# Rows and results of the expert tiles in rings of eight, the destination kept as a whole number, one step of each tile a slot later, and a table's steps placed elsewhere

## Chip, core and metric

One core of one Trainium2 chip runs the whole program. The metric is device time in microseconds (us) of one execution, lower is better. The engines are PE (TensorE), DVE (VectorE), ACT (ScalarE), POOL (GpSimd) and SP (SyncE, which only issues DMAs); each works through its own list of instructions in order, and semaphores tie them together.

## What is computed

Two layers over 32 batches of 128 tokens, 128 wide. The first is attention with 16 heads of 8, a bias of 32 x 16 x 128 x 128 and a key mask, then a 512-wide feed-forward part; the second normalises, picks two of eight experts for each token, and adds the experts' results, weighted by gates:

```python
probs = jax.nn.softmax(h_flat @ router_w, axis=-1)
gates, idx = jax.lax.top_k(probs, TOPK)            # TOPK = 2
gates = gates / gates.sum(-1, keepdims=True)
...
hid = jax.nn.relu(jnp.einsum('nd,edf->nef', h_flat, exp_w1) + exp_b1)   # 8 experts, 128 -> 512
eout = jnp.einsum('nef,efd->ned', hid, exp_w2) + exp_b2                 # 512 -> 128
y = jnp.einsum('ned,ne->nd', eout, combine)
return x + y.reshape(x.shape)
```

## The kernel before

**Batch slots.** The program is written out flat. `all_slots` runs slots -4 to 37; in a slot every engine works on several batches at once, each at another stage (batch b begins its scores in slot b and is routed in slots b+5 to b+7). Each engine's order within a slot is fixed by hand. In routing, a token's row (its 128 values, its destination in the result as column 136, its gate as column 137) is scattered by POOL into `rows_scr` in HBM (L604), sorted by expert.

**Tiles.** The sorted rows are worked on in 78 tiles of 128: 55 for batches 0 to 23 and 23 for batches 24 to 31. Before the first tile can load, DVE must have worked out a table (`table_pads`, then `table_runs`, `table_experts`, `table_rows`: 13 short steps, each waiting for the one before) and SP must have padded the experts' regions (`pad_rows`, L491, which needs only `table_pads`). A tile n passes through tile slots:

- SP, slot n-3: `load_rows` (L508) brings its rows into `rows_in`, a ring of four.
- DVE, slot n-1: `fetch_expert` reads the expert's number from the table (L1096) and copies that expert's weights into `w_now` (L1102), a ring of four.
- PE, slot n: transposes the rows (L1419); ACT copies them out (`h_mt`, L741). DVE, slot n: copies destination and gate out of the rows (`dest_i` L1130 and `gate_m` L1131, rings of four); the copy waits until the scatter of tile n-4 has landed (`y_out`).
- PE, slot n+1: the first product (L1410); ACT applies bias and ReLU (L747). PE, slot n+2: the second product (L1427).
- DVE, slot n+2: adds the bias (`y_b`, L1122); ACT, slot n+2: multiplies by the gate (`y_g`, L755, ring of four). POOL, slot n+3: scatters the result into `y_scr` (L614).

The first 20 tile slots are woven into the last batch slots: `tile_in_drain` puts four of them into each of the slots 33 to 37, at places 0 to 3 ("hooks") within the slot. The rest follow in `other_tiles`. Near the end SP loads the results back in pieces of 256 KB (`load_piece`, L519), DVE adds them to the residual (L1112), and SP stores them (L526). PE and ACT names that come up below: L1467, L1490, L1497, L1513 and L1544 are PE's steps of a batch (second normalisation's transpose, attention output's transpose, first product of the feed-forward part, third normalisation's transpose, second product); L1171, L1241 and L1250 are the DVE steps `ctx_n`, `z_3` and `act_1` that feed three of them.

Of the kernel before, what the change touches and what calls it, by code (L numbers as in the profile page):

```python
# [25 lines left out]
P = 128  # L26
# [38 lines left out]
PIECE_SLOT = TILES_AT[1] + 6  # L65
# [112 lines left out]
def other_tiles(tile_slot, after=None):  # L178

    for s in range(EARLY, TILES + 4):  # L180
        tile_slot(Slot(0, s))
        if after and s in after:
            after[s]()
# [6 lines left out]
def ring_turns(r, tiles):  # L190

    return len(range(r, tiles, 4))


def build(nc, a, out):
    ctx = ExitStack()
    with ctx:
# [58 lines left out]
        rows_in = sb("rows_in", [P, 4, ROW])  # L256
        dest_i = sb("dest_i", [P, 4], I32)
        gate_m = sb("gate_m", [P, 4])
# [3 lines left out]
        y_g = sb("y_g", [P, 4, P])  # L262
# [48 lines left out]
        def bank(name):  # L311
# [47 lines left out]
        rows_loaded = [sem(f"rows_loaded{r}") for r in range(4)]  # L359
        (mp_t, mp_up, mp_dn, ma_ht, ma_relu, ma_y, mv_meta, mv_w, mv_y) = (  # L360
            sem(n) for n in ("mp_t", "mp_up", "mp_dn", "ma_ht", "ma_relu", "ma_y", "mv_meta", "mv_w", "mv_y"))
        y_out = [sem(f"y_out{r}") for r in range(4)]
# [14 lines left out]
        def _(sp):  # L377
# [122 lines left out]
            def load_rows(n):  # L500
                if n.v in TILES_AT:
                    half_ready(TILES_AT.index(n.v))
                wait(sp, mp_t, n.v - 3)
                settle(sp, n)
                wait(sp, mv_meta, n.v - 3)
                settle(sp, n)
                first = sp.value_load(tab[0:1, 1, bass.ds(n.v, 1)], min_val=0, max_val=ROWS_AT[HALVES] - P)
                sp.dma_start(rows_in[:, n.ring(4)], rows_scr[bass.ds(first, P), :]).then_inc(rows_loaded[n.ring(4)], 16)  # L508

            def load_piece(i):  # L510
# [3 lines left out]
                if i in (0, EARLY_PIECES):  # L514
                    for r in range(4):
                        sp.wait_ge(y_out[r], 16 * ring_turns(r, TILES if i else TILES_AT[1]))
# [26 lines left out]
            for s in range(TILES + 4):  # L543
# [10 lines left out]
        def _(pool):  # L554
# [26 lines left out]
            step(nc.gpsimd.memset(zero_row[:, DEST:DEST + 1], float(NOWHERE)), 14)  # L581
# [112 lines left out]
        def _(act):  # L694
# [41 lines left out]
            def tile_slot(s):  # L736
# [13 lines left out]
                n = s.tile(2)  # L750
                if n:

                    act.wait_ge(mv_y, n.v + 1)
                    wait(act, y_out[n.ring(4)], 16 * n.turn(4))
                    nc.scalar.activation(y_g[:, n.ring(4)], y_b[:, n.ring(2)], ACT.Copy,  # L755
                                         scale=gate_m[:, n.ring(4):n.ring(4) + 1]).then_inc(ma_y, 1)

            def slot(s):
# [6 lines left out]
                if n:  # L765
# [3 lines left out]
                    nc.scalar.activation(row[:, n.ring(4), :, DEST], dest_tab[:, n.v, :], ACT.Copy).then_inc(a_dest, 1)  # L769
# [92 lines left out]
        def _(dve):  # L862
# [252 lines left out]
            def tile_slot(s):  # L1115
                if s.tile(-1):
                    fetch_expert(s.tile(-1))
                n = s.tile(2)
# [17 lines left out]
            def slot(s):  # L1136
# [463 lines left out]
```

## Time and profile before

| | |
|---|---|
| median of 3 runs | 611.01 us (610.28 to 612.81) |
| the profiled execution | 612.89 us, of which the span in the profile 610.9 us |
| batch slots alone | 0 to about 389.6 us |
| slot 32, then slots 33 to 37 with 20 tile slots | 389.6 to 404.5, then to about 470 us |
| the other 58 tile slots | to about 600 us |
| last loads, additions, stores | to 610.9 us |

Busy shares of the span are averages over stages that are limited by different engines, so they say little by themselves; the stages have to be read one at a time, and in each the wait that ends last.

### The profile page before, as it was taken

Reading aid. Unit: us, or ns where it says so; the run is one execution under the profiler, and the core shown is the slowest. Engines: PE = TensorE matmul, PEld = TensorE weight load, DVE = VectorE, ACT = ScalarE, POOL = GpSimd, SP = SyncE. Lnnn points to the kernel's source line nnn. Section 1 sums busy time; section 2 is a strip of 40 time slices with the busy share of each in tenths; the row PEclk is TensorE's granted clock in tenths of the full one; section 3 lists DMA queues with packets and bytes.
Section 4 is the critical chain, followed back from the end, with each engine's and each line's share of the span. In section 5 each row is a group of like instructions: output and inputs, shape, how many; then the busy total and the mean of one; then the engine's idle time right before and its main releaser. Section 6 shows DMA issues by size and latency. Waiting matters only on the chain.

```text
span 610.9 us, 16073 instructions
## 1 busy us (share of the span) xinstructions
PE 505.9 (83%) x4414; PEld 410.9 (67%) x4414; DVE 457.2 (75%) x2551; ACT 357.1 (58%) x1010; POOL 384.1 (63%) x459
## 2 busy tenths in 40 slices
PE   0637998889988988988998999577789799999881
PEld 0424666667766766766766666467778799999880
DVE  5365698899899999899999899965546555555762
ACT  1416556556656656656656655335657687878771
POOL 6125467578787787787787787725556555555441
PEclk9999899999999999999999999879989999999996
DMA  8588999979878879878868971111112232223653
GB/s 213 158 209 202 234 291 241 295 220 247 192 217 209 193 203 232 192 210 225 207 167 218 230 174 50 42 48 38 54 48 66 61 97 76 66 55 104 191 168 106
DMA packets 153648, 98.54 MB, mean 161 GB/s; under 512 B 13544, under 2 KB 146107, under 8 KB 153560
## 3 DMA queue, kind: packets, MB, share of 16 engines
q1 hardware_dynamic: 149016, 88.79, 57.0%
q0 software_dynamic: 4544, 8.73, 4.1%
q8 instruction: 36, 0.59, 0.4%
q14 instruction: 52, 0.43, 0.2%
HBM read 68.76 MB, written 29.64 MB: 161 GB/s over the span
## 4 chain that ended last, share of the span: by engine, by line
PE 27%; DVE 23%; DMA 14%; issue 12%; POOL 8%; ACT 5%; DVEq 2%; SPq 2%; POOLq 0%; ACTq 0%
DMA y_scr<-y_g,dest_i 9%; PE t_ps L1387 4%; DVE score L971 4%; PE c_ps L1397 4%; DMA k_st<-part_scr 3%; POOL y_scr L614 3%; POOL score L587 3%; PE s_ps L1410 3%; PE m L1497 3%; PE s_ps L1373 2%; PE s_ps L1377 2%; DVE hot_b L1198 2%; DVEq L1096 2%; PE m L1544 1%; PE t_ps L1427 1%
## 5 line engine op out<-in xcount | busy, mean ns | idle before, releaser
L971 DVE CUSTOM_DVE_ANT_0 score<-s_ps,score 128x128 f32<-128x128 f32 x512 | 132.3, 278 | 37.2 <-PE s_ps L1377 36.7
L587 POOL TENSOR_TENSOR score<-score,top 128x512 f32<-128x512 f32 x128 | 132.5, 1036 | 15.5 <-DVE top L971 14.8
L614 POOL DMA_INDIRECT y_scr<-y_g,dest_i x78 | 86.1, 1104 | 72.6 <-ACT y_g L755 47.8
L1410 PE MATMUL s_ps<-h_mt,score 128*128 128x128 f32 x624 | 87.0, 284 | 14.2 <-ACT h_mt L741 14.2
L734 ACT ACTIVATE prob<-t_ps 128x512 f32<-128x512 f32 x128 | 75.8, 592 | 25.6 <-PE t_ps L1387 25.3
L1410 PEld LDWEIGHTS s_ps<-h_mt,score 128*128 128x128 f32 x624 | 78.1, 196 | 17.8 <-ACT h_mt L741 17.7
L747 ACT ACTIVATE hid<-s_ps,score 128x128 f32<-128x128 f32 x312 | 88.7, 374 | 0.3 <-PE s_ps L1410 0.2
L1387 PE MATMUL t_ps<-ident_r,score 128*128 128x128 f32 x512 | 84.0, 287 | 1.1 <-DVE gamma L945 1.1
L1102 DVE COPY score<-w_e 128x1156 f32 x78 | 60.3, 774 | 30.9 <-issue 27.0
L604 POOL DMA_INDIRECT rows_scr<-row,slot_i x64 | 65.0, 1015 | 17.8 <-issue 15.3
L1387 PEld LDWEIGHTS t_ps<-ident_r,score 128*128 128x128 f32 x512 | 55.6, 142 | 21.1 <-issue 19.2
L645 POOL TENSOR_TENSOR rs<-mv,m_half 128x1 f32<-128x1 f32 x32 | 18.1, 564 | 80.3 <-DVE mv L997 80.3
L1397 PE MATMUL c_ps<-prob,v_pad 128*32 128x128 f32 x1024 | 55.2, 288 | 6.6 <-ACT prob L734 5.7
L1373 PE MATMUL s_ps<-mask_b,ident_b 128*128 128x512 bf16 x128 | 50.3, 393 | 11.8 <-issue 8.5
L1377 PE MATMUL s_ps<-k_st,q_st 128*128 128x256 bf16 x256 | 50.4, 280 | 0.0
L755 ACT ACTIVATE y_g<-y_b,gate_m 128x128 f32<-128x128 f32 x78 | 31.8, 407 | 30.5 <-DVE y_b L1122 30.1
L1427 PE MATMUL t_ps<-score,hid 128*128 128x128 f32 x312 | 43.3, 284 | 0.0
L1427 PE MATMUL c_ps<-score,hid 128*128 128x128 f32 x312 | 41.6, 276 | 0.3 <-ACT hid L747 0.3
L971 DVE DVE_READ_ACCUMULATOR2_ANT top<- 128x1 f32 x512 | 41.4, 81 | 0.0
L1427 PEld LDWEIGHTS t_ps<-score,hid 128*128 128x128 f32 x312 | 39.6, 199 | 0.0
L1397 PEld LDWEIGHTS c_ps<-prob,v_pad 128*32 128x32 f32 x1024 | 20.4, 108 | 27.0 <-ACT prob L734 10.4
L1427 PEld LDWEIGHTS c_ps<-score,hid 128*128 128x128 f32 x312 | 37.9, 192 | 0.6 <-ACT hid L747 0.5
(194 smaller groups left out, 1114.2 us busy)
## 6 DMA issues: line engine op xcount, KB each, us to landing
score<-in_bias_dram SPq DMA_DIRECT2D x64, 512.0 KB, 6.0
part_scr<-qk_p SPq DMA_DIRECT2D x64, 192.0 KB, 3.7
q_st<-part_scr SPq DMA_DIRECT2D x16, 512.0 KB
k_st<-part_scr SPq DMA_DIRECT2D x32, 256.0 KB
rows_in<-rows_scr SPq DMA_DIRECT2D x78, 69.0 KB
part_scr<-qk_p SPq DMA_DIRECT2D x32, 128.0 KB, 3.0
w_e<-in_exp_w_dram SPq DMA_DIRECT2D x16, 256.0 KB, 4.2
k_st<-y_scr SPq DMA_DIRECT2D x16, 256.0 KB, 3.4
```

What stands on the lines that cost most here:

```text
L587: nc.gpsimd.tensor_tensor(sl, sl, top[:, n.ring(2), 4 * c:4 * c + 4].unsqueeze(2).broadcast_to((P, 4, P)), ALU.subtract).then_inc(g_sub, 1)
L604: nc.gpsimd.indirect_dma_start(rows_scr[:, :], bass.IndirectOffsetOnAxis(ap=slot_i[:, n.ring(4), k:k + 1], axis=0), row[:, n.ring(4), k, : ...
L614: nc.gpsimd.indirect_dma_start(y_scr[:, :], bass.IndirectOffsetOnAxis(ap=dest_i[:, n.ring(4):n.ring(4) + 1], axis=0), y_g[:, n.ring(4)], N ...
L734: nc.scalar.activation(prob[:, c % 2], t_ps[c % 2][:, :], ACT.Exp).then_inc(a_exp, 1)
L747: ins = nc.scalar.activation(hid[:, n.ring(2), c], s_ps[n.ring(2)][:, c * P:(c + 1) * P], ACT.Relu, bias=w_now[n.ring(4)][:, X_B1 + c:X_B1 ...
L971: ins = nc.vector.tensor_tensor_reduce(score[:, n.ring(4), h, :], s_ps[c % 2][:, k * P:(k + 1) * P], score[:, n.ring(4), h, :], 1.0, -3.4e ...
L1373: mm(ps[:, :], ident_b[:], mask_b[:, j_r, b].unsqueeze(1).broadcast_to((P, 4, P)), start=True, stop=False, skip_group_check=True)
L1377: ins = mm(ps[:, k * 2 * P:(k + 1) * 2 * P], q_st[:, j_r, pr, b * P:(b + 1) * P], k_st[:, j_r, :, pr, b * P:(b + 1) * P], start=False, sto ...
L1387: ins = pe.transpose(t_ps[c % 2][:, k * P:(k + 1) * P], score[:, n.ring(4), 4 * c + k, :], ident[:])
L1397: ins = mm(c_ps[VC * k:VC * (k + 1), c * P:(c + 1) * P], v_pad[:, n.ring(4), 4 * c + k, :], prob[:, c % 2, k * P:(k + 1) * P], start=True, ...
L1410: ins = mm(s_ps[n.ring(2)][:, c * P:(c + 1) * P], w_now[n.ring(4)][:, X_W1 + c * P:X_W1 + (c + 1) * P], h_mt[:, n.ring(2)], start=True, st ...
L1427: ins = mm(d_m[n.ring(2)][:, 0:P], hid[:, n.ring(2), c], w_now[n.ring(4)][:, X_W2 + c * P:X_W2 + (c + 1) * P], start=(c == 0), stop=(c == ...
```

## The change

- `rows_in` and `y_g` become rings of eight, with eight semaphores each for loads and scatters. SP now waits, before it loads the rows of tile n, for the scatter of tile n-8, and no longer for DVE's copies.
- DVE's copies `dest_i` and `gate_m` are gone. ACT writes the destination into the row as an integer, so POOL's scatter takes its offsets and ACT its gate straight from `rows_in`.
- `y_b` of tile n is made in DVE's slot n+3, ahead of the expert's copy there; `y_g` in ACT's slot n+3; the scatter in POOL's slot n+4. Pieces begin one slot later.
- DVE's hooks 0, 1 and 2 move to later places in a batch slot: behind `ctx_n` and the top-8, behind `z_3`, and behind the counting of positions.
- The first table: `table_pads` one batch slot earlier (30 for 31), `table_runs` behind `z_3` of slot 32 rather than ahead of `ctx_n`, the rest behind the residual's addition.

```diff
-PIECE_SLOT = TILES_AT[1] + 6
+PIECE_SLOT = TILES_AT[1] + 7
...
             def load_rows(n):
                 if n.v in TILES_AT:
                     half_ready(TILES_AT.index(n.v))
+                r, turn = n.v % 8, n.v // 8
                 wait(sp, mp_t, n.v - 3)
-                settle(sp, n)
-                wait(sp, mv_meta, n.v - 3)
-                settle(sp, n)
+                wait(sp, y_out[r], 16 * turn)
...
             def tile_slot(s):
-                n = s.tile(3)
+                n = s.tile(4)
...
                     nc.gpsimd.indirect_dma_start(
-                        y_scr[:, :], bass.IndirectOffsetOnAxis(ap=dest_i[:, n.ring(4):n.ring(4) + 1], axis=0),
+                        y_scr[:, :], bass.IndirectOffsetOnAxis(ap=rows_in[:, r, DEST:DEST + 1].bitcast(I32), axis=0),
...
-                    nc.scalar.activation(y_g[:, n.ring(4)], y_b[:, n.ring(2)], ACT.Copy,
-                                         scale=gate_m[:, n.ring(4):n.ring(4) + 1]).then_inc(ma_y, 1)
+                    nc.scalar.activation(y_g[:, r], y_b[:, n.ring(2)], ACT.Copy,
+                                         scale=rows_in[:, r, GATE:GATE + 1]).then_inc(ma_y, 1)
...
             def tile_slot(s):
-                if s.tile(-1):
-                    fetch_expert(s.tile(-1))
-                n = s.tile(2)
+                n = s.tile(3)
                 if n:
                     dve.wait_ge(mp_dn, n.v + 1)
                     wait(dve, ma_y, n.v - 1)
                     nc.vector.tensor_tensor(y_b[:, n.ring(2)], d_m[n.ring(2)][:, 0:P],
                                             w_now[n.ring(4)][:, X_B2:EXPERT], ALU.add).then_inc(mv_y, 1)
-                n = s.tile(0)
-                if n:
-
-                    r = n.ring(4)
-                    dve.wait_ge(rows_loaded[r], 16 * (n.turn(4) + 1))
-                    wait(dve, y_out[r], 16 * n.turn(4))
-                    nc.vector.tensor_copy(dest_i[:, r:r + 1], rows_in[:, r, DEST:DEST + 1])
-                    nc.vector.tensor_copy(gate_m[:, r:r + 1], rows_in[:, r, GATE:GATE + 1]).then_inc(mv_meta, 1)
+                if s.tile(-1):
+                    fetch_expert(s.tile(-1))
...
-                if s.b == NB - 1:
+                if s.b == NB - 2:
                     table_pads(0)
```

DVE's instructions in batch slot 32 of the kernel before, from the gates of a batch (`row<-gate`) to the gelu product (`act`); `run`, `past`, `first_f` and `tab` are the table:

```order
L1048 TENSOR_SCALAR row<-gate 128x1 x2
L1068 SCALAR_TENSOR_TENSOR run<-count,base_e 1x8
...
L1089 TENSOR_TENSOR first_f<-first_f,first_t 1x55
L1090 TENSOR_SCALAR tab<-first_f,count 1x55
L1168 RECIPROCAL r_den<-m 128x16
L1171 TENSOR_TENSOR ctx_n<-m,r_den 128x128
...
L1241 TENSOR_SCALAR z<-resid,mv,rs 128x128
L1250 SCALAR_TENSOR_TENSOR act<-up_t,m 128x512
```

The same place of the changed kernel:

```order
L1046 TENSOR_SCALAR row<-gate 128x1 x2
L1152 RECIPROCAL r_den<-m 128x16
L1155 TENSOR_TENSOR ctx_n<-m,r_den 128x128
...
L1226 TENSOR_SCALAR z<-resid,mv,rs 128x128
L1066 SCALAR_TENSOR_TENSOR run<-count,base_e 1x8
...
L1237 SCALAR_TENSOR_TENSOR act<-up_t,m 128x512
L1253 TENSOR_TENSOR resid<-m,resid 128x128
L1077 TENSOR_TENSOR past<-run,iota_t 1x385
...
L1088 TENSOR_SCALAR tab<-first_f,count 1x55
L1264 TENSOR_TENSOR m<-m,count 128x8
```

The ten rows of the table no longer stand ahead of `ctx_n`; four of them stand ahead of the gelu product and six behind the residual's addition.

DVE in the pure tile slots of the kernel before, one tile slot and the beginning of the next (L1096 reads the expert's number from the table, `score<-w_e` is the copy of the weights):

```order
L1096 TENSOR_LOAD tab
L1096 ISA x2
L1102 ISA
L1102 COPY score<-w_e 128x1156
L1122 TENSOR_TENSOR y_b<-t_ps,score 128x128
L1130 CAST dest_i<-rows_in 128x1
L1131 COPY gate_m<-rows_in 128x1
```

And of the changed kernel:

```order
L1118 TENSOR_TENSOR y_b<-t_ps,score 128x128
L1094 TENSOR_LOAD tab
L1094 ISA x2
L1100 ISA
L1100 COPY score<-w_e 128x1156
```

The two small copies are gone, and the addition, now of the tile before, stands ahead of the table's read. PE's list has the same instructions in the same order in both kernels.

## Rows read from the trace of the kernel before

**Rows 1.** The profiler's page: the span.

```profile
span 610.9 us, 16073 instructions
```

**Rows 2.** Stretches: length, busy us (instructions) per engine, clock, DMA share, GB/s.

```profile
389.60:404.50 14.90, 8.02 (x71) 6.02 (x72) 10.81 (x43) 4.84 (x13) 6.83 (x9) 0.77 0.18 54
404.50:470.10 65.60, 53.17 (x397) 50.44 (x397) 37.77 (x182) 37.40 (x140) 36.60 (x36) 0.90 0.18 51
470.10:485.00 14.90, 11.13 (x89) 10.16 (x89) 9.13 (x39) 9.12 (x35) 7.42 (x8) 1.00 0.19 55
485.00:560.00 75.00, 72.50 (x635) 71.22 (x634) 43.97 (x149) 61.00 (x224) 40.88 (x38) 1.00 0.26 72
560.00:600.00 40.00, 32.51 (x276) 31.16 (x275) 23.61 (x75) 26.85 (x98) 18.42 (x19) 1.00 0.58 163
```

**Rows 3.** Waits over the whole span: us in total, times, longest.

```profile
DVE score L1102 <- issue: 27.0, 48, 1.0
DVE dest_i L1130 <- DMA y_scr<-y_g,dest_i: 25.1, 29, 2.3
```

**Rows 4.** PE in order of time: start, us, count, idle before and its releaser.

```profile
382.37 1.05 PE L1497 MATMUL m<-h,w 128*128 128x128 f32 x8
...
396.72 0.47 PE L1490 MATMUL m<-ident_r,ctx_n 128*128 128x128 f32 x1 [5.65 <-DVE ctx_n L1171]
...
397.42 1.91 PE L1497 MATMUL m<-h,w 128*128 128x128 f32 x8
...
407.95 0.48 PE L1490 MATMUL m<-ident_r,ctx_n 128*128 128x128 f32 x1 [2.24 <-DVE ctx_n L1171]
```

**Rows 5.** DVE in order of time, slots 31 and 32.

```profile
388.72 0.87 DVE L1064 CAST pad_i<-count 1x8 int32<-1x8 f32 x1
...
390.97 0.14 DVE L1068 SCALAR_TENSOR_TENSOR run<-count,base_e 1x8 f32<-1x8 f32 x1
...
395.81 0.24 DVE L1090 TENSOR_SCALAR tab<-first_f,count 1x55 int32<-1x55 f32 x1
...
399.99 0.69 DVE L1250 SCALAR_TENSOR_TENSOR act<-up_t,m 128x512 f32<-128x512 f32 x1 [1.99 <-ACT up_t L819]
```

**Rows 6.** SP's DMA issues, merged: start, us from first to last, count.

```profile
390.62 8.51 SPq L491 DMA_DIRECT2D rows_scr<-zero_row  x8
402.57 66.84 SPq L508 DMA_DIRECT2D rows_in<-rows_scr  x23
```

**Rows 7.** DVE in order of time, slots 33 and 36.

```profile
415.44 0.29 DVE L1122 TENSOR_TENSOR y_b<-t_ps,score 128x128 f32<-128x128 f32 x1 [3.58 <-PE t_ps L1427]
...
449.85 0.15 DVE L1130 CAST dest_i<-rows_in 128x1 int32<-128x1 f32 x1 [1.11 <-DMA y_scr<-y_g,dest_i]
```

**Rows 8.** PE in order of time, slots 35 and 36.

```profile
440.07 0.33 PE L1513 MATMUL m<-ident_r,z 128*128 128x128 f32 x1 [2.46 <-DVE z L1241]
...
453.64 1.31 PE L1410 MATMUL s_ps<-h_mt,score 128*128 128x128 f32 x8 [2.56 <-ACT h_mt L741]
```

**Rows 9.** PE in order of time: the transposes of tiles 20, 63, 64 and 77.

```profile
469.14 0.27 PE L1419 MATMUL t_ps<-ident_r,rows_in 128*128 128x128 f32 x1
...
560.38 0.27 PE L1419 MATMUL t_ps<-ident_r,rows_in 128*128 128x128 f32 x1
...
562.27 0.27 PE L1419 MATMUL t_ps<-ident_r,rows_in 128*128 128x128 f32 x1
...
593.30 0.27 PE L1419 MATMUL t_ps<-ident_r,rows_in 128*128 128x128 f32 x1
```

**Rows 10.** POOL, groups by line from 485 to 560 us: busy, mean ns, idle before.

```profile
L614 POOL DMA_INDIRECT y_scr<-y_g,dest_i x38 | 41.5, 1092 | 34.6 <-ACT y_g L755 21.5 <-issue 13.1
```

**Rows 11.** The chain that ended last: two landings of a scatter.

```profile
502.88 2.60 DMA y_scr<-y_g,dest_i
...
578.66 4.30 DMA y_scr<-y_g,dest_i
```

**Rows 12.** DMA issues: count, KB each, us to landing (median).

```profile
rows_scr<-zero_row SPq DMA_DIRECT2D x16, 69.0 KB, 1.7
```

More of the change, by code:

```diff
@@ L178, in other_tiles @@
 def other_tiles(tile_slot, after=None):
-    for s in range(EARLY, TILES + 4):
+    for s in range(EARLY, TILES + 5):
         tile_slot(Slot(0, s))
@@ L190, in ring_turns @@
 def ring_turns(r, tiles):
-    return len(range(r, tiles, 4))
+    return len(range(r, tiles, 8))
 def build(nc, a, out):
@@ L255, in build @@
         tab = sb("tab", [1, 2, TILES], I32)
-        rows_in = sb("rows_in", [P, 4, ROW])
-        dest_i = sb("dest_i", [P, 4], I32)
-        gate_m = sb("gate_m", [P, 4])
+        rows_in = sb("rows_in", [P, 8, ROW])
         h_mt = sb("h_mt", [P, 2, P])
@@ L261, in build @@
         y_b = sb("y_b", [P, 2, P])
-        y_g = sb("y_g", [P, 4, P])
+        y_g = sb("y_g", [P, 8, P])
         x_in = sb("x_in", [P, 2, 2, P])
@@ L358, in build @@
         TAB_STEPS = 13
[L359 to L362, printed above, removed]
+        rows_loaded = [sem(f"rows_loaded{r}") for r in range(8)]
+        (mp_t, mp_up, mp_dn, ma_ht, ma_relu, ma_y, mv_w, mv_y) = (
+            sem(n) for n in ("mp_t", "mp_up", "mp_dn", "ma_ht", "ma_relu", "ma_y", "mv_w", "mv_y"))
+        y_out = [sem(f"y_out{r}") for r in range(8)]
         y_loaded = [sem(f"y_loaded{r}") for r in range(8)]
@@ L514, in load_piece @@
                 if i in (0, EARLY_PIECES):
-                    for r in range(4):
+                    for r in range(8):
                         sp.wait_ge(y_out[r], 16 * ring_turns(r, TILES if i else TILES_AT[1]))
@@ L542, in _ @@
                 load_rows(tile_at(n))
-            for s in range(TILES + 4):
+            for s in range(TILES + 5):
                 tile_slot(Slot(0, s))
@@ L768, in slot @@
                     wait(act, g_rows[n.ring(4)], 32 * n.turn(4))
-                    nc.scalar.activation(row[:, n.ring(4), :, DEST], dest_tab[:, n.v, :], ACT.Copy).then_inc(a_dest, 1)
+                    nc.scalar.activation(row[:, n.ring(4), :, DEST:DEST + 1].bitcast(I32), dest_tab[:, n.v, :].unsqueeze(2),
+                                         ACT.Copy).then_inc(a_dest, 1)
                     nc.scalar.activation(row[:, n.ring(4), :, 0:P + E],
@@ L1115, in tile_slot @@
             def tile_slot(s):
[L1116 to L1118 removed]
+                n = s.tile(3)
                 if n:
@@ L1243, in slot @@
                 scores(s.batch(0), 2)
-                tile_in_drain(s, 2, tile_slot)
+                if s.b == NB:
+                    table_runs(0)
+                tile_in_drain(s, 1, tile_slot)
                 n = s.batch(3)
@@ L1418, in tile_slot @@
                     wait(pe, ma_ht, n.v)
-                    pe.transpose(t_m[:, 0:P], rows_in[:, n.ring(4), 0:P], ident[:]).then_inc(mp_t, 1)
+                    pe.transpose(t_m[:, 0:P], rows_in[:, n.v % 8, 0:P], ident[:]).then_inc(mp_t, 1)
                 n = s.tile(2)
```

26 lines of the change are left out of this document (13 added, 13 removed).

## Prediction

> **What bounds the kernel now.** I read the page first, for the span of 610.9 us [rows 1]. Up to about 389 us the change moves nothing but one small DVE step, so I leave that part at its time. Next the stretches [rows 2]: the mean granted clock is 1.00 in three of them but 0.77 and 0.90 in the two where the tiles begin, which points to long idle times of TensorE there. The reader is to see how far PE's busy time falls short of each stretch: in slot 32 PE works 8.02 of 14.9 us, in slots 33 to 37 53.17 of 65.6, around the second table (470.1 to 485) 11.13 of 14.9, in the pure tile slots 72.5 of 75, and in the stretch with the pieces 32.51 of 40. DVE's shares are 0.73, 0.58, 0.61, 0.59 and 0.59. So the tile part is bound by waits that go round between engines, and where these are short, by PE.
>
> Which waits? By the totals [rows 3] DVE waits 25.1 us, 29 times, for a scatter of results to land before it may overwrite `dest_i`; and 27.0 us, 48 times, before the copy of the weights for nothing but the read of the expert's number. They lie in one loop: scatter n-4 lands, DVE copies the destination of tile n, then only fetches weights and makes `y_b` of tile n-1, ACT makes `y_g`, POOL issues scatter n-1. In time this is 2.6 us of landing in the quiet stretch and 4.3 with the pieces [rows 11], plus about 0.15 for the copy, 0.6 + 0.7 for number and weights, 0.3 and 0.4 for `y_b` and `y_g`, and 1.7 for POOL's issue (41.5 us busy for 38 with 13.1 us of "issue" ahead are 1.09 + 0.34 = 1.43, which I round up since it starts from standing) [rows 3, 10]: 6.4 us for three tiles, 2.1 a tile, and 8.1 us or 2.7 a tile with the pieces.
>
> PE's own pace: tiles 63 and 64 follow each other at 562.27 - 560.38 = 1.89 us, with no idle time between [rows 9]. From tile 20 to tile 77 it takes 593.30 - 469.14 = 124.16 us for 57 tiles, 2.18 each. At 1.89 it would be 107.7: 16.4 us is all that the pure tile slots can give.
>
> **The change part by part, against the span of 610.9 us.** (The profiled execution took 612.89 us; the median is 611.01. I take the saving in the span off the median.)
>
> *A. The table in slot 32.* Before, the ten steps run from 390.97 to 396.05 [rows 5] ahead of `ctx_n`, and PE stands still for 5.65 us; behind that the same eight products take 1.91 us where they took 1.05, the granted clock being at its lower level of 1.2 GHz in place of 2.4 [rows 4]. DVE later waits 1.99 us for tanh before the gelu product [rows 5]. After, `table_runs` lies in that wait and the rest behind the residual. DVE does the same steps, so it only wins its own idle time: of 14.9 us it is busy 10.81 [rows 2], idle 4.1; with two waits filled I take 3 us. `table_pads` (0.87 us [rows 5]) moves from slot 31 to slot 30, equally on DVE's path: nothing. The rows of tile 0 were issued at 402.57, 6.5 us after the table's end, because the eight pads were issued only from 390.62 on [rows 6]; with the pads one slot earlier the table's end becomes the condition. It comes about 1 to 2.5 us later than before, near 398, and SP can issue at once, so tile 0 doesn't wait. If that cover is gone (pads still late), the 3 us are lost. **A = 3 us, between 0 and 4.1.**
>
> *B. Slots 33 to 37.* DVE's hook 0 stood ahead of `ctx_n`: PE waited 2.24 us [rows 4]. `y_b` in the same slot as its product made DVE stand 3.58 us for PE, with `act_1` and POOL's next steps queued behind it [rows 7]; hook 1 ahead of `z_3` cost PE 2.46 us, and the wait for a scatter 1.11 us on DVE and, through `coef` and `h_f`, 2.56 us on PE [rows 7, 8]. The change takes away each of these orders: `y_b` needs a product that PE finished a slot ago, the scatter's landing isn't waited for on DVE, `ctx_n` and `z_3` go first. What it can't beat is work. PE is busy 53.17 us, at a mean clock of 0.90 over 65.6 us, that is 13.1 us at the lower level; about half of it worked, so some 6 us are stretched time and PE's work is some 47 [rows 2]. DVE's is 37.77 plus some 20 reads of the number at 0.56 (27.0 over 48) less 40 small copies at 0.07, about 46; POOL's 36.60 with its issues about the same [rows 2, 3]. Three engines within a few us of 47, tied in order, won't run at 47: for the chain of products, gelu, powers and transposes between them I leave 8 to 9 us. **B = 10 us (65.6 to about 55.5), between 4 and 17.**
>
> *C. The second table, 470.1 to 485.* PE idles 3.8 us [rows 2]. The three groups of table steps stay in DVE's tile slots 20 to 22, but without the wait behind them. **C = 2, between 0 and 3.8.** Against it stands POOL: in slots 36 and 37 it has four scatters of results and two of rows a slot, and one pair more for batch 31; it ends up to 3 us behind, and rows of tile n now wait for scatter n-8. I charge **1.5 us** once.
>
> *D. Pure tile slots, 485 to 560.* 75 us hold 38.5 tiles at 1.95 on average; PE idles 2.5 [rows 2], and by 1.89 a tile the most is about 4. **D = 3, between 1.5 and 4.5.** DVE's work per tile (43.97 / 38 = 1.16 us) and POOL's 1.43 to 1.7 stay below PE's [rows 2, 10].
>
> *E. With the pieces, 560 to 600.* From tile 64 to 77, 13 tiles, 31.03 us, 2.39 each [rows 9]; at 1.89 it is 24.6, so at most 6.4. The loop over the scatter was 2.7 here and is gone. In its place stands the ring of eight: rows landing (1.7 us for 69 KB quiet [rows 12], say 3.5 here), three slots and a bit to `y_b`, 0.4 for `y_g`, 1.7 at POOL, 4.3 to land: about 11 us plus three slots of 1.9, 16.7 for eight tiles, 2.1 a tile. **E = 4, between 0 and 6.4.**
>
> A page of the Trainium skill speaks against this part: "DMA: Bandwidth & Descriptors", section "Latency and other measured facts", has HBM access at 0.2 us on average and 2 us at high load. Here the same scatter lands after 2.60 us in the quiet stretch and after 4.30 with the pieces [rows 11], so the trace agrees in kind; by that rule a denser stretch would lengthen both landings again and E would be nearer 1 than 4. None of the numbers in the sum is taken from it.
>
> *F. Rest.* Removing 156 small copies matters only within B to E. The last tile's path (`y_b`, `y_g`, scatter, load of pieces, sum, store: 17.6 us from tile 77's transpose to the end, 610.9 - 593.3 [rows 1, 9]) has the same steps; the later slot costs nothing there, since the engines have nothing else. The destination as an integer changes no duration that I can see: **0**, between -1 and +1.
>
> Sum: 3 + 10 + 2 - 1.5 + 3 + 4 = 20.5 us. 611.0 - 20.5 = **590.5 us**.
>
> **The rivals.**
>
> *1. The gain is capped by another loop or by POOL (590.5 becomes about 601).* A scatter's issue takes 1092 ns on average and up to 1.7 us with what lies ahead of it [rows 10], and DVE will copy weights more densely beside it. If POOL's time for a tile went to 1.9 to 2.0 us it would be the pace in B, D and E; then B gives 5, D 1, E 2, A and C 3 and 1, less 1.5, about 10.5: 600.5. For it: in slots 34 to 37 POOL has the powers and row scatters besides. Against: it has 0.2 us a tile to spare even at 1.7. "GPSIMD Engine Reference" of the Trainium skill, section "Key points", says that GpSimd shares its SBUF interfaces with VectorE and contends with DVE instructions that have two SBUF inputs; the copy of the weights has one, and no row here separates the two.
>
> *2. All loops go and the slots close up (about 582).* B 15, A 4, C 3, D 4, E 5, less 1.5: 29.5, so 581.5. For it: low-clock time goes with PE's idle time; against: three engines with nearly equal work.
>
> *3. Slower than before: rows starve PE.* SP's load of tile n waits for scatter n-8, in order, with pads, pieces and stores queued behind it on SP. The loop of E at 16.7 us for eight tiles decides from 8 x 2.18 = 17.4 us on. If both landings were 2 us longer and POOL ran 3 us behind throughout, it would be 23.7 us, 2.96 a tile, over 57 tiles 45 us more, less 13 us of A and B: about 640. In the quiet stretch the landings of 2.6 and 1.7 make it 3.5 us shorter than E's, so that it can hold only from tile 64 on: 13 tiles at 3 instead of 2.39 are 8 us, which A and B outweigh. For slower the starving must begin in the drain.
>
> *4. It does next to nothing.* If hooks and tables only trade places, DVE's order still serves PE late (say `y_b` now late in hook 2, behind the gelu product), A and B give 3 together and the rest 0 to 2: about 608 to 610.
>
> **How the numbers follow.** Chances: forecast with its own range of 585 to 597, 0.45; rival 1 (597 to 606) 0.22; rival 2 (578 to 585) 0.17; rival 4 (606 to 613) 0.10; rival 3 0.06. The range from 580 to 604 leaves out part of rival 2's far end, part of rival 1's and rivals 3 and 4, together about 0.2. A measurement of this kernel tells about 0.5% (3 us) from no change. Faster by over 0.5% (below 608) are the forecast, rivals 1 and 2 and half of 4: 0.89; within 0.5%: 0.05; slower: 0.06.
>
> **What the changed profile would show.** A: no idle time of 5 us on PE in slot 32, the first row load within 1 us of the table's last step, tile 0's transpose at 401 to 403. B: from tile 0 to tile 20 about 55 us for 63.7, fewer instructions at 1.2 GHz. C to E: 2.0 a tile or less from tile 26 to 64, 2.1 in the pieces. Wrong it would be if PE waited for DMA `rows_in`, or DVE for `y_scr` through SP; if POOL had no idle time in the pure tile slots (rival 1); or if PE's waits in slots 33 to 37 were as long as before under other names (rival 4).

## The result

| | before | changed | ratio (95% interval) |
|---|---|---|---|
| median of 4 runs each, us | 610.64 (608.12 to 612.81) | 586.13 (585.58 to 587.78) | 0.9604 (0.9562 to 0.9647) |
| span of the profiled execution, us | 610.9 | 584.4 | |

The change makes the kernel 24.5 us faster (4.0%), where 20.5 were forecast. The profile's page of the changed kernel first:

```profile
span 584.4 us, 15839 instructions
```

Its stretches, against [rows 2] (length, busy us and instructions of PE, PEld, DVE, ACT and POOL, granted clock, DMA share, GB/s):

```profile
387.70:401.25 13.55, 8.11 (x81) 5.98 (x80) 11.75 (x49) 5.85 (x16) 7.74 (x11) 0.95 0.11 29
401.25:450.73 49.48, 46.21 (x384) 44.89 (x384) 34.50 (x141) 36.45 (x138) 33.78 (x35) 0.94 0.23 62
450.73:465.00 14.27, 13.09 (x118) 12.90 (x117) 9.80 (x26) 10.80 (x43) 9.03 (x9) 1.00 0.30 82
465.00:540.00 75.00, 73.59 (x652) 72.60 (x651) 40.34 (x77) 61.20 (x230) 38.03 (x39) 1.00 0.28 76
540.00:572.00 32.00, 27.91 (x240) 26.74 (x238) 20.48 (x39) 23.03 (x86) 17.78 (x16) 1.00 0.69 191
```

The second row is the main thing: from tile 0 to tile 20 PE has 3.3 us without work in 49.48, where the same twenty tiles took 63.73 [rows 9, with tile 0 at 405.41]. In slot 32 the clock is 0.95 for 0.77. The waits of the whole span, against [rows 3]:

```profile
DVE score L1100 <- DVE y_b L1118: 31.0, 68, 0.8
PE t_ps L1410 <- DMA rows_in<-rows_scr: 5.3, 9, 1.4
POOL y_scr L611 <- ACT y_g L752: 52.6, 52, 2.5
```

DVE's 25.1 us for the landing of scatters are gone. The read of the expert's number still costs 31.0 / 68 = 0.46 us ahead of each copy; it is now put down to `y_b`, the instruction in front of it. And PE waits for rows, nine times, which it did not do before: the sign that the prediction had named as its undoing. POOL's scatters (the answer to [rows 10]) stand still for as long as they work:

```profile
L611 POOL DMA_INDIRECT y_scr<-y_g,rows_in x39 | 38.7, 993 | 37.8 <-ACT y_g L752 36.5 <-issue 1.3
```

Slot 32 in order of time, first PE and then DVE and SP, against [rows 4 to 6]:

```profile
390.68 1.05 PE L1488 MATMUL m<-h,w 128*128 128x128 f32 x8
...
398.23 0.63 PE L1450 MATMUL m<-ident_r,ctx_u 128*128 128x128 f32 x4 [2.36 <-DVE count L1274]
401.01 0.45 PE L1458 MATMUL m<-ident_r,n 128*128 128x128 f32 x1 [2.16 <-DVE resid L1140]
401.25 0.43 PE L1410 MATMUL t_ps<-ident_r,rows_in 128*128 128x128 f32 x1
```

```profile
392.23 0.17 DVE L1066 SCALAR_TENSOR_TENSOR run<-count,base_e 1x8 f32<-1x8 f32 x1
...
396.75 0.24 DVE L1088 TENSOR_SCALAR tab<-first_f,count 1x55 int32<-1x55 f32 x1
```

```profile
379.64 8.52 SPq L489 DMA_DIRECT2D rows_scr<-zero_row  x8
397.81 4.95 SPq L505 DMA_DIRECT2D rows_in<-rows_scr  x5
```

The one idle time of 5.65 us is now two of 2.36 and 2.16, and the eight products take 1.05 us instead of 1.91. The first load of rows follows the table's last step by 0.8 us (397.81 against 396.75 + 0.24), and tile 0 is transposed at 401.25. The tail, as the chain that ended last shows it from tile 77 on:

```profile
566.90 0.30 ACT y_g L752
...
567.96 0.91 POOL y_scr L611
...
569.58 0.96 POOL y_scr L611
...
570.85 0.97 POOL y_scr L611
571.82 0.30 POOLq L197
572.13 2.08 DMA y_scr<-y_g,rows_in
```

Three scatters stand one behind the other there. From tile 77's transpose at 565.28 to the end it is 19.1 us, for 17.6 before.

### The profile page after: what moved, and what is told of

Same layout as the page of the kernel before. It is cut to its first block, busy times and chain, and to the rows that moved or that the text cites. A ratio compares the mean times of both kernels' runs of the same rounds, so it can differ in the third digit from the quotient of the medians.

```text
span 584.4 us, 15839 instructions
## 1 busy us (share of the span) xinstructions
PE 495.8 (85%) x4414; PEld 404.1 (69%) x4414; DVE 447.3 (77%) x2395; ACT 354.1 (61%) x1010; POOL 380.4 (65%) x459
## 4 chain that ended last, share of the span: by engine, by line
PE 38%; DVE 22%; issue 9%; POOL 7%; DMA 7%; SPq 6%; ACT 4%; DVEq 0%; POOLq 0%; ACTq 0%
PE s_ps L1401 7%; PE t_ps L1378 5%; DVE score L969 5%; PE c_ps L1388 4%; PE t_ps L1418 3%; PE c_ps L1418 3%; PE m L1488 3%; POOL score L584 2%; POOL y_scr L611 2%; PE m L1535 2%; PE s_ps L1368 2%; PE s_ps L1364 2%; DVE hot_b L1184 2%; DMA k_st<-part_scr 2%; DMA y_scr<-y_g,rows_in 2%
## 5 line engine op out<-in xcount | busy, mean ns | idle before, releaser
L584 POOL TENSOR_TENSOR score<-score,top 128x512 f32<-128x512 f32 x128 | 132.6, 1037 | 14.8 <-DVE top L969 14.2
L611 POOL DMA_INDIRECT y_scr<-y_g,rows_in x78 | 82.6, 1058 | 61.5 <-ACT y_g L752 52.6
L730 ACT ACTIVATE prob<-t_ps 128x512 f32<-128x512 f32 x128 | 75.8, 592 | 27.1 <-PE t_ps L1378 26.9
L1401 PE MATMUL s_ps<-h_mt,score 128*128 128x128 f32 x624 | 83.8, 278 | 0.7 <-ACT h_mt L737 0.7
L1401 PEld LDWEIGHTS s_ps<-h_mt,score 128*128 128x128 f32 x624 | 76.8, 194 | 0.9 <-ACT h_mt L737 0.8
L1418 PE MATMUL t_ps<-score,hid 128*128 128x128 f32 x312 | 41.4, 275 | 0.0
L969 DVE DVE_READ_ACCUMULATOR2_ANT top<- 128x1 f32 x512 | 41.1, 80 | 0.0
L737 ACT ACTIVATE h_mt<-t_ps 128x128 f32<-128x128 f32 x78 | 21.6, 277 | 30.8 <-PE t_ps L1410 30.7
L1418 PEld LDWEIGHTS t_ps<-score,hid 128*128 128x128 f32 x312 | 37.9, 192 | 0.0
```

The lines of the kernel that those rows point to most:

```text
L584: nc.gpsimd.tensor_tensor(sl, sl, top[:, n.ring(2), 4 * c:4 * c + 4].unsqueeze(2).broadcast_to((P, 4, P)), ALU.subtract).then_inc(g_sub, 1)
L611: nc.gpsimd.indirect_dma_start(y_scr[:, :], bass.IndirectOffsetOnAxis(ap=rows_in[:, r, DEST:DEST + 1].bitcast(I32), axis=0), y_g[:, r], No ...
L730: nc.scalar.activation(prob[:, c % 2], t_ps[c % 2][:, :], ACT.Exp).then_inc(a_exp, 1)
L969: ins = nc.vector.tensor_tensor_reduce(score[:, n.ring(4), h, :], s_ps[c % 2][:, k * P:(k + 1) * P], score[:, n.ring(4), h, :], 1.0, -3.4e ...
L1401: ins = mm(s_ps[n.ring(2)][:, c * P:(c + 1) * P], w_now[n.ring(4)][:, X_W1 + c * P:X_W1 + (c + 1) * P], h_mt[:, n.ring(2)], start=True, st ...
L1418: ins = mm(d_m[n.ring(2)][:, 0:P], hid[:, n.ring(2), c], w_now[n.ring(4)][:, X_W2 + c * P:X_W2 + (c + 1) * P], start=(c == 0), stop=(c == ...
```

## The experiments

All kernels are read in the same pieces: from slot 29's `r_den` (the DVE step ahead of `ctx_n`; at 361.40 before and 360.19 in the changed kernel) to the transpose of tile 0, then between transposes, then from tile 77 to the end. Up to slot 29 all kernels have the same program, and their profiled executions still arrive there between 358.6 and 364.6 us, so the pieces are sharper than the spans. In the table all times are us; the last column is PE's wait for `rows_in`. (In the expectations of e11 and e12 this `r_den` is called slot 30's, a miscount by one.)

| kernel | median | ratio to before | to tile 0 | 0-20 | 20-35 | 35-63 | 63-77 | tail | rows |
|---|---|---|---|---|---|---|---|---|---|
| before | 611 | 1 | 44.0 | 63.7 | 34.7 | 56.5 | 32.9 | 17.6 | 0 |
| changed | 586.13 | 0.9604 | 41.1 | 49.5 | 32.3 | 53.2 | 29.0 | 19.1 | 5.3 |
| e1 rings alone | 597.71 | 0.9772 | 44.5 | 57.3 | 34.0 | 53.2 | 27.4 | 17.9 | 2.7 |
| e2 y in its old slot | 586.01 | 0.9588 | 41.1 | 49.5 | 33.3 | 53.2 | 26.9 | 17.9 | 2.2 |
| e3 hooks old | 588.67 | 0.9624 | 41.0 | 50.2 | 32.4 | 53.2 | 30.9 | 18.6 | 5.9 |
| e4 table old | 591.28 | 0.9661 | 44.8 | 49.1 | 32.4 | 53.2 | 29.6 | 18.8 | 6.3 |
| e5 rings and table | 594.86 | 0.9763 | 41.0 | 57.3 | 33.3 | 53.2 | 27.8 | 17.5 | 2.5 |
| e6 hooks and table | 597.06 | 0.9791 | 41.0 | 54.3 | 34.3 | 54.7 | 31.6 | 17.4 | 0 |
| e7 copies in rings of eight | 595.68 | 0.9766 | 44.8 | 59.0 | 32.0 | 53.2 | 26.6 | 17.7 | 0.2 |
| e8 twelve, y old | 580.79 | 0.9521 | 41.0 | 49.3 | 30.4 | 53.1 | 26.5 | 17.5 | 0 |
| e9 twelve | 577.10 | 0.9457 | 41.0 | 47.7 | 28.6 | 53.1 | 26.5 | 18.2 | 0 |
| e10 six | 651.41 | 1.0632 | 41.0 | 60.9 | 43.8 | 82.4 | 42.8 | 18.8 | 52.4 |
| e11 pads old | 586.32 | 0.9598 | 42.0 | 48.2 | 32.8 | 53.2 | 30.1 | 18.4 | 5.5 |
| e12 e7 with hooks and table | 583.19 | 0.9533 | 41.0 | 50.6 | 31.7 | 53.2 | 27.5 | 17.6 | 1.0 |

The 95% intervals of the ratios are the value +-0.004 to +-0.007. The kernel before was timed beside each group (e1 to e4: 612.19, e5 to e8: 610.35, e9 to e12: 611.3 us). Each piece comes from one profiled execution. How far such a piece can be trusted shows where kernels have the same code in it: tiles 35 to 63 take 53.1 or 53.2 us in every kernel with rings of eight or twelve, but tiles 63 to 77 take 29.0, 30.9, 29.6 and 30.1 in the changed kernel, e3, e4 and e11, and the way to tile 0 takes 44.0, 44.8 and 44.8 before, in e4 and in e7. Differences of a piece by 1 us, with the pieces' loads (63 to 77) by 2 us, say little by themselves.

### One part alone, and each part taken away (e1 to e4)

My theory was the prediction's: each part brings its own term. The rival: the parts overlap, and y's later slot is worth nothing once the hooks are better.

**e1**, the kernel before with the rings and the integer destination, everything else as before:

```diff
-        rows_in = sb("rows_in", [P, 4, ROW])
+        rows_in = sb("rows_in", [P, 8, ROW])
...
-                wait(sp, mv_meta, n.v - 3)
+                wait(sp, y_out[r], 16 * turn)
```

> The kernel before with one part of the change alone: rings of eight, the destination as an integer in the row, no small DVE copies; y, hooks and table stand where they stood. Theory (two separate causes: a loop through the scatter's landing in the pure tile slots, and DVE's order in slots 33 to 37): tiles 20 to 77 take about 114.6 us as in the changed kernel (124.2 before), the drain from tile 0 to 20 stays near 61 of 63.7 us, the whole near 600 us. Rival (the later slot of y is what frees the pure tile slots, since DVE then no longer waits for PE's product of the same slot): tiles 20 to 77 stay at 120 us or more, the whole at 606 or more.

**e2**, the changed kernel with y a slot earlier on DVE, ACT and POOL:

```diff
             def tile_slot(s):
-                n = s.tile(3)
+                if s.tile(-1):
+                    fetch_expert(s.tile(-1))
+                n = s.tile(2)
                 if n:
                     dve.wait_ge(mp_dn, n.v + 1)
```

> The changed kernel with y_b and y_g back in slot n+2, behind the fetch, and the scatter in slot n+3. Theory: in the pure tile slots nothing changes (114 to 116 us from tile 20 to 77), in the drain DVE again stands for PE's product (3.6 us before the first y_b, 0.9 us before gelu products), so 49.5 us become 53 to 56 and the whole 590 to 593 us; the tail gets 0.8 us shorter. Rival (the order of the hooks does it all, y's slot is free): 585 to 587 us.

**e3**, DVE's hooks at their old places, for example:

```diff
+                tile_in_drain(s, 0, tile_slot)
                 n = s.batch(2)
...
                     nc.vector.max(top8[:], lg).then_inc(v_rt, 1)
-                tile_in_drain(s, 0, tile_slot)
```

> The changed kernel with DVE's hooks 0, 1 and 2 where they were before (ahead of ctx_n, behind the scores of step 1 and of step 2). Theory: ctx_n and z_3 again come late behind fetches of 1.4 us each, 49.5 us in the drain become 53 to 55, the whole 590 to 592. Rival (with no waits left inside the hooks their place doesn't matter): 586 to 587.

**e4**, the first table's steps and its pads at their old places:

```diff
                     gates(s.batch(7))
+                if s.b == NB:
+                    table_runs(0)
+                    table_experts(0)
+                    table_rows(0)
```

> The changed kernel with the table's thirteen steps where they were before (pads at the end of slot 31, the rest ahead of ctx_n in slot 32). Theory: PE stands 5 to 6 us in slot 32 and then works at 1.2 GHz, tile 0 comes 3 us later, the whole 589 to 590 us. Rival (the time is only moved: DVE has the same work and what is late in slot 32 is caught up in the drain): under 587.5.

Measured: 597.7, 586.0, 588.7 and 591.3 us. The rings alone bring 6.4 us from tile 0 to 20 (63.7 to 57.3) and 9.5 behind it, about 14 of the 25. The table is worth 44.8 - 41.1 = 3.7 us to tile 0. y's later slot, taken away, costs nothing, as e2's rival had it. The hooks cost 0.7 us in the batch slots; e3 as a whole is 2.5 us slower, between its theory and its rival, but 1.9 of that lie between tiles 63 and 77, where its code is the changed kernel's. e4 comes out 5 us slower (3.7 in the piece that it changes), where its theory had 3 to 4, and e1 2.3 us better than its theory. Yet 57.3 - 49.5 = 7.8 us lie between the rings alone and the whole. So either hooks and y's slot cure the same wait, so that one of them is enough, or the table has an effect behind tile 0.

### Two cures for one wait (e5)

The kernel before with rings and table; hooks and y are as they were. Against the changed kernel:

```diff
+                tile_in_drain(s, 0, tile_slot)
                 n = s.batch(2)
...
-                n = s.tile(3)
+                n = s.tile(2)
                 if n:
                     dve.wait_ge(mp_dn, n.v + 1)
```

> The kernel before with the rings of eight and the new place of the first table, but with y's slot AND the hooks as before. From tile 0 to tile 20 the rings alone took 57.3 us, all of the change 49.5, the change without y's later slot 49.5, without the new hooks 50.2. Theory: y's later slot and the hooks are two cures of one illness (DVE standing at y_b for PE's second product, with ctx_n, z_3 and act_1 queued behind), so either is enough and without both the stretch is back at 56 to 57.5 us: 586 + 7 to 8 = about 594 us. Rival: the 7.8 us between the rings alone and the whole come from the table's place (TensorE not standing still in slot 32, its clock higher after it), and hooks and y's slot are worth the 0 to 2.5 us that each cost when taken away alone: the stretch is then 50 to 51.5 us and the time 587 to 589 us.

Measured: 594.9 us and 57.3 us from tile 0 to 20, inside the first theory's 56 to 57.5 and where the rings alone stood. The waits for PE's second product show what both cure. In e1, with neither cure, from 405 to 463 us (waiting for, us in total, times, longest):

```profile
DVE y_b L1120 <- PE t_ps L1416: 9.7, 8, 3.0
DVE y_b L1120 <- PE c_ps L1416: 1.5, 3, 0.8
```

In e2, with the hooks alone, from 402 to 451 us:

```profile
DVE y_b L1120 <- PE c_ps L1418: 1.5, 4, 0.5
DVE y_b L1120 <- PE t_ps L1418: 0.2, 1, 0.2
```

In e3, with y's slot alone, from 405 to 454 us:

```profile
DVE y_b L1118 <- PE t_ps L1417: 2.0, 3, 1.1
DVE y_b L1118 <- PE c_ps L1417: 1.6, 4, 0.7
```

In e5, again with neither, they are 9.8 and 1.5 us. 11.2 us of DVE standing in front of `ctx_n`, `z_3` and `act_1` become 1.7 by the hooks and 3.6 by y's slot; with both, in the changed kernel from 401 to 451 us, the list of waits has no such line. Asking a slot later or asking further down in the batch slot both do it; one of the two is enough.

### Are the rings needed, and what in them (e6, e7, e12)

**e6** has hooks and table on the kernel before, and no rings:

```diff
-                if s.b == NB:
-                    table_runs(0)
-                    table_experts(0)
-                    table_rows(0)
-                tile_in_drain(s, 0, tile_slot)
                 n = s.batch(2)
...
                     nc.vector.max(top8[:], lg).then_inc(v_rt, 1)
+                tile_in_drain(s, 0, tile_slot)
```

**e7** leaves everything as before but the distance of the wait:

```diff
-        dest_i = sb("dest_i", [P, 4], I32)
-        gate_m = sb("gate_m", [P, 4])
+        dest_i = sb("dest_i", [P, 8], I32)
+        gate_m = sb("gate_m", [P, 8])
...
-                    wait(dve, y_out[r], 16 * n.turn(4))
+                    wait(dve, y_out[q], 16 * (n.v // 8))
```

with `q` the tile's number modulo 8 and `y_g` in eight too. **e12** is e6 and e7 together.

> The kernel before with only the new hooks and the new places of the first table: rings of four, the two small copies and the wait for the scatter of tile n-4 stay, y's slot as before. Theory: the loop over the scatter is a bound of its own; from tile 20 to 77 it costs its 9.5 us in full (124 us, as before), and from tile 0 to 20 it holds the stretch near 55 us although the hooks are good: 586 + 9.5 + 6 = about 601 us, DVE's wait for the scatter at 20 to 28 us in total. Rival: with the hooks in place the scatter has landed in time during the batch slots, so that stretch is near 50 us and only the later stretch pays: 595 to 596 us. Second rival: hooks are worth nothing without the rings: 607 us or more.

> The kernel before with only dest_i, gate_m and y_g in rings of eight (eight semaphores for the scatters): the copies by DVE stay, rows_in stays a ring of four, hooks, table and y's slot as before. DVE's wait is then for the scatter of tile n-8. Theory: what the rings bring (597.7 us for all of them alone) is the distance of that wait and nothing else: 598 us, DVE's wait for the scatter gone, tile 20 to 77 at about 115 us. Rival: the copies themselves (0.15 us each and a wait for the rows to land, ahead of nothing but in DVE's order in each tile slot) cost too, about 156 x 0.07 = 11 us of DVE's time of which a part shows in the batch slots: 600 to 603 us. Other rival: since rows are loaded after DVE's copies and not after scatter n-8, PE never waits for rows and the time is up to 2.7 us better than 597.7: 595 us.

> The kernel before with DVE's copies of destination and gate kept but in rings of eight with y_g (rows_in a ring of four), with the new hooks and the new place of the first table, and y's slot as before: everything of the change but the integer in the row and y's later slot. Theory: what counts of the rings is the distance to the awaited scatter. Tile 0 at 41.0 us behind slot 30's r_den, tiles 0 to 20 in 50 us, tiles 20 to 77 in the 111.7 us that the copies in rings of eight gave alone (without PE's waits for rows), tail 17.6: 361 + 41 + 50 + 111.7 + 17.6 + 1.9 = 583 us, faster than the change. Rival: in slots 33 to 37 DVE's copies wait for rows to land, with everything behind them, so the stretch stays near 53 us and the time is 586 to 588 us.

e6 comes out at 597.1 us, between its theories (601 and 595.5): the wait for the scatter stays at 20.0 us,

```profile
DVE dest_i L1130 <- DMA y_scr<-y_g,dest_i: 20.0, 27, 2.5
```

but behind tile 20 it costs 120.5 - 114.5 = 6 us and not 9.5. Behind tile 20 e6 has the code of the kernel before, which took 124.2 us there; no run shows where these 3.7 us come from. From tile 0 to 20 the hooks and the table without the rings bring 9.4 us (63.7 to 54.3) and the rings without them 6.4; together they bring 14.2 and not 15.8, so what is said to be the part of each depends on which is taken first. e7 brings 14.7 us without any integer in a row, as much as e1 (ratios 0.9766 and 0.9772): what counts is the distance to the awaited scatter. With the 156 small copies the batch slots take 1.7 us more (59.0 for 57.3); behind them e7 is 3 us quicker than e1 (111.7 for 114.6), and PE's wait for rows is 0.2 us for 2.7, since its loads need not wait for a scatter. With hooks and table added (e12) it takes 583.2 us, as forecast, 3.1 us less than the changed kernel with the pads as before (e11) on the same chip; all of its runs (581.1 to 584.7) lie below all of e11's (585.6 to 588.3). These two differ in y's slot and in the pads as well. The kernel that differs from e12 by the integer alone is e2, and from slot 29's `r_den` to the end e2 takes 221.8 us and e12 221.5; their ratios, 0.9588 and 0.9533, have intervals that overlap. So the integer in the row is no gain with rings of eight, and no proven loss: it saves the copies (49.5 us for 50.6 from tile 0 to 20) and keeps a row's buffer until the scatter has landed (PE waits 2.2 us for rows, for 1.0).

### The size of the rings (e8, e9, e10)

```diff
-        rows_in = sb("rows_in", [P, 8, ROW])
+        rows_in = sb("rows_in", [P, 12, ROW])
...
-        y_g = sb("y_g", [P, 8, P])
+        y_g = sb("y_g", [P, 12, P])
```

with twelve semaphores each; e8 has y in its old slot besides, and e10 has 6 in place of 12.

> The changed kernel with rings of twelve for eight, and y's addition, gate and scatter back one tile slot earlier. PE waited for rows 2.2 us with y in its old slot and 5.3 us with y in its new one. Theory: a longer ring takes away these waits (the load of tile n then asks for scatter n-12), and the end keeps the shorter tail of 17.9 us: 586.0 - 2 = about 584 us, no wait of PE for rows_in above 0.2 us outside the second table. Rival: the waits for rows lie at the second table's pads on SP and at tile 17, where SP's queue and not the ring is late, or DVE and POOL are the pace there: PE's waits stay and the time is 586 us.

> The changed kernel with rings of twelve for eight, y's steps in their new, later slots. With rings of eight tiles 63 to 77 take 29 to 31 us in the three kernels with y's later slot and 26.5 to 27.8 in those without it; the tail behind tile 77 is 18.6 to 19.1 us against 17.4 to 17.9. Theory: y's later slot costs in two places, the ring (each turn of the loop over rows is a slot longer, so rows come late) and the tail (the last three scatters run one behind the other). Rings of twelve cure the first and not the second: tiles 20 to 77 in 110 us, no wait of PE for rows, tail near 19 us, 582 to 583 us. Rival: with the ring cured, y's slot costs nothing and the time is the 580.8 us of rings of twelve with y in its old slot. Other rival: rings of twelve bring nothing here, 586 us.

> The changed kernel with rings of six for eight. The loop over a place in the ring, by the prediction, is rows landing, three slots and a bit, y_b, y_g, POOL's issue and the scatter's landing: 16.7 us with the pieces, 3.5 us less in the quiet stretch. Theory: this loop is a bound whose price goes with its length over the ring's size: 13.2 / 6 = 2.2 us a tile in the quiet stretch (tiles 35 to 63 in 61 us for 53.2) and 2.8 with the pieces (tiles 63 to 77 in 39 us for 29), first half more still: 586 + 8 + 10 = about 604 us, PE's wait for rows_in above 15 us in total. Rival: the quiet loop is shorter than I made it (below 11.4 us), tiles 35 to 63 stay at 53 us and only the first tiles and the pieces pay: 590 to 595 us.

e8 takes 580.8 us, 3 us less than its theory, and PE's wait for rows is gone. Rings of twelve with y late (e9) are the best kernel of the study, 577.1 us (575.8 to 580.2), ratio 0.9457 (0.9407 to 0.9507), better than all three expectations; the changed kernel with the old pads (e11) took 586.3 us beside it on the same chip. e9's stretches from tile 35 to 77:

```profile
475.98:529.06 53.08, 53.08 (x479) 53.08 (x478) 29.80 (x56) 44.84 (x169) 28.08 (x28) 1.00 0.25 69
529.06:555.60 26.54, 26.54 (x241) 26.54 (x240) 21.16 (x40) 22.42 (x85) 16.43 (x14) 1.00 0.82 228
```

PE is busy without a gap, at 26.54 / 14 = 1.90 us a tile, through the pieces too: PE's work is the bound there. Rings of six are slower than the kernel before, ratio 1.063 (1.058 to 1.068), and much slower than either theory. Its stretch from tile 35 to 63 and its waits:

```profile
510.40:592.80 82.40, 63.34 (x477) 60.68 (x477) 29.51 (x56) 44.69 (x168) 28.09 (x29) 0.90 0.16 43
```

```profile
POOL y_scr L611 <- ACT y_g L752: 120.8, 62, 4.8
PE t_ps L1410 <- DMA rows_in<-rows_scr: 52.4, 43, 3.6
```

One turn of its loop in the chain that ended last (start, us, what):

```profile
504.97 0.34 PE t_ps L1410
...
505.76 0.89 ACT hid L743 x3
506.64 0.30 ACT y_g L752
506.99 0.71 issue
507.70 2.37 DMA y_scr<-y_g,rows_in
510.14 0.27 SPq L504
...
510.71 0.04 SPq L505
...
510.86 1.93 DMA rows_in<-rows_scr
...
512.84 0.34 PE t_ps L1410
```

What counts is the order in which each engine does its steps. The transpose of tile n releases ACT's `h_mt` of n and `hid` of n-1, and only behind these, in ACT's order, stands `y_g` of n-3; its scatter must land before SP may load tile n-3+6 = n+3. One turn takes 512.84 - 504.97 = 7.87 us and moves on by three tiles, in general by k-3 for rings of k. That makes 7.87 / 3 = 2.62 us a tile for six (measured 82.4 / 28 = 2.94). The turn shown is one of the shorter ones: three tiles took 7.6 to 12.2 us between tile 20 and 63 and 8.8 on average, some landings in the chain being longer (3.39 us at 516.75). From 7.87 it is 7.87 / 5 = 1.57 us a tile for eight and 0.87 for twelve, from 8.8 it is 1.76 and 0.98, all below PE's 1.89. With the pieces the landings are longer: in the changed kernel the scatter lands after 3.7 us (median) between 540 and 562 us, and one load of rows in its chain takes 3.18:

```profile
DMA to landing us min/median/max: 3.3/3.7/4.3
```

The turn becomes 7.87 + (3.7 - 2.37) + (3.18 - 1.93) = 10.5 us: 10.5 / 5 = 2.09 for eight (measured 29.0 / 14 = 2.07, and 2.11 to 2.20 in e3, e4 and e11), 10.5 / 9 = 1.16 for twelve (1.90, PE's pace), and 10.5 / 6 = 1.74 for eight with y a slot earlier, where `y_g` of n-2 follows `h_mt` of n and the turn moves on by k-2, if the rest of it is as long (26.9 / 14 = 1.92 in e2, near PE's pace; 1.96 and 1.99 in e1 and e5, where PE still waited 0.6 and 1.1 us for rows there). For six it would give 3.5 where 42.8 / 14 = 3.06 were measured, at a DMA share of 0.50 for 0.69. So the count tells which stretches behind tile 35 the ring bounds and which PE does, and how long the turn takes only to 10 or 15%. It was made from these traces after the runs, and no run was forecast with it. Before that I have only the outcome: twelve for eight gave 1.8 us from tile 0 to 20 and 3.7 from 20 to 35, with PE's wait for rows gone.

y's slot then reads as follows. It costs one tile of the k-3 and the tail: 18.4 to 19.1 us with rings of eight and y late, 17.5 to 17.9 with y in its old slot. It lets DVE ask later for PE's product: with rings of twelve, 1.6 us from tile 0 to 20 and 1.8 from 20 to 35 (e9 against e8), where PE was idle 3.0 and 1.0 us in e8 and 1.8 and 0 in e9. With rings of eight the times are the same (586.0 and 586.1), as if gain and loss cancelled. e8 and e9 ran beside different runs of the kernel before, and their ratios' intervals overlap, so that e9 beats e8 is likely and not settled.

### The pads (e11)

```diff
-                if s.b == NB - 2:
+                if s.b == NB - 1:
                     table_pads(0)
```

> The changed kernel with table_pads alone back in slot 31 (its old one). SP issues the eight pads in 8.5 us and the first rows behind them, so the first load of rows goes out at about 388.5 + 1.9 + 8.5 + 3 = 402 us on the clock of the kernel before, against 397.8 now, behind the table's last step at 396.8. Theory: the earlier pads are what turns the table's new place into time; tile 0's transpose is then again 44 to 45 us behind slot 30's r_den and not 41, and the time is 586 + 3 = 589 us. Rival: tile 0's transpose waits for PE's own work in slot 33, the rows have 3.4 us to spare, and the time stays at 586 to 587 us.

586.3 us, as the rival has it. The first load goes out at 399.80, the table being done at 396.85, and tile 0's transpose waits 0.38 us for its rows; to tile 0 it is 42.0 us for 41.1, within what the next stretch gives back (48.2 for 49.5). The cover that I had priced at all of A's 3 us is worth at most 1.0.

## Why the prediction came out as it did

From slot 29 on the changed kernel is 25.3 us shorter by the pieces (24.5 by the medians), 4.8 more than the 20.5 of the sum: 0.1 less in A, 4.25 more in B, 2.1 more in C to E, 1.5 less in F.

**A, the table: 3 forecast, 2.9 measured** to tile 0 (44.0 to 41.1; 3.7 by e4), for the reason given: DVE wins its own idle time. That the 3 us "are lost" with late pads was wrong (e11).

**B, slots 33 to 37: 10 forecast, 14.25 measured** (63.73 to 49.48), inside its bounds and the largest miss. The mechanisms were right, the term that was mis-sized is the allowance: "for the chain of products, gelu, powers and transposes between them I leave 8 to 9 us". PE's work was 46.2 us, as estimated (47), and only 3.3 us were left over (1.8 with rings of twelve: 47.68 us, PE busy 45.85). That the estimate of 47 came near is in part luck: of 13.1 us at the lower clock it has "about half" worked and 6 us stretched, but half of 13.1 us at half the clock is 3.3 us stretched. In the trace PE worked through nearly all of it; from 408 to 412 us, at a clock of 0.50, it was busy for 4.00 of 4.00 us. The rings alone give 6.4 of the 14.25, and y's slot or the hooks the other 7.8 (taken the other way round, 9.4 for hooks and table and 4.8 for the rings); the list of B's single waits did not say that two of its edits remove the same one.

**C, D and E, tiles 20 to 77: 7.5 forecast, 9.6 measured** (124.16 to 114.55). By stretches it is 2.4 from tile 20 to 35, where 0.5 was left for C less 1.5 for POOL; 3.3 from 35 to 63, for D's 3 (its "38.5 tiles at 1.95" is a miscount, there are 37 transposes between 485 and 560 us, one every 2.02 us, from which its bound of about 4 does follow); and 3.9 from 63 to 77, for E's 4. POOL was not the pace: its scatters stood still for 37.8 us beside 38.7 of work from 465 to 540 us. The Trainium skill ("DMA: Bandwidth & Descriptors", section "Latency and other measured facts") has HBM access at 0.2 us on average and 2 us at high load. In kind the trace agrees again, with a median landing of 2.5 us at a DMA share of 0.28 and 3.7 us with the pieces. But that still denser traffic would lengthen the landings further and bring E near 1 is not borne out: from 540 to 562 us, at a share of 0.78, none is longer than 4.3 us, which the kernel before already had, and in e9 PE has no gap at a share of 0.82.

**F, the rest: 0 forecast, a loss of 1.5 measured** in the tail. "The later slot costs nothing there, since the engines have nothing else" failed: the engines had each other's last steps. `y_g` stands behind the last `hid`, and three scatters come one after the other; the last begins at 570.85, 5.6 us behind tile 77's transpose. 0.7 of the loss lies in the last load of pieces (4.91 us for 4.22), which other runs with y late do not show in full (18.2 to 18.8).

**The rivals.** 1 and 4 fell; for 1, POOL's scatters did not slow down beside the closer weight copies (993 ns on average for 1092). 2 came nearest of them (581.5, 4.6 us off, where the forecast was 4.4 off), by the same route as the forecast. 3 was a real mechanism at the wrong size: PE waited for rows 5.3 us, and rings of twelve, which remove it, bring more than that, 9 us (e9), of which 0.9 in the tail. My loop had the right members, but I put "three slots of 1.9" into it as a fixed length and divided by eight. These slots stretch with the loop. At eight, with the pieces, the two ways of counting agree (2.1 and 2.09); at six mine gave 2.2 in the quiet stretch and the chip 2.94. Two places fewer in the ring make a kernel slower than the one before.

Of the signs, PE's idle time in slot 32, tile 0 at 401 to 403, 2.0 a tile or less behind tile 26 (53.2 / 28 = 1.90) and 2.1 with the pieces (2.07) came as named; tiles 0 to 20 took 49.5 us and not 55, and PE waited for rows although the time was right.

## What to carry to other kernels

Take a ring of k buffers whose buffer is released m of the ring's own steps behind its refill, and call c the part of the turn outside these steps. The ring then runs at about c / (k - m) a step; here this told which stretches the ring bounds, and the pace to 10 or 15%. Count m along the order of every engine in the turn, since an instruction that stands behind another tile's work belongs to that tile. Moving a step one slot later eases the engine that waited and spends one place of every ring around it, so enlarge the ring in the same edit. Before two edits are added up, ask whether they remove the same wait; and before an extra small copy is dropped, ask which buffer it let go early.

## What the runs showed of the hardware that I had not expected

In e10 the granted clock was 1.00 from 466.6 to 510.4 us, with PE busy 31.4 of 43.8 us, and 0.90 from 510.4 to 592.8, with PE busy 63.3 of 82.4. The idle times are of the same kind in both, waits for rows, with the longest (3.6 us, at 568.2) in the second. The pace was nearly the same, 43.75 / 15 = 2.92 and 82.44 / 28 = 2.94 us a tile, and still 31.1 / 11 = 2.83 in the first without the second table (tiles 24 to 35). So most of what e10 takes beyond 2.62 us a tile is there at the full clock too. Reading a scatter's offsets out of the rows themselves, one of the 138 values that a partition holds of a row, costs no more than from the small `dest_i`: 993 ns a scatter on average for 1092 [rows 10], 971 for 974 at the median.
